# Moving one small TensorE transpose ahead of the second norm's transposes in a two-layer attention and FFN kernel

## The chip, the cores and the metric

The kernel runs on one core of a Trainium2 chip. The metric is the device time of one execution in microseconds, taken as the median of several runs. A profile shows one execution instruction by instruction. The core has five engines that run side by side and meet by semaphores: TensorE (PE, with its weight loads listed as PEld), VectorE (DVE), ScalarE (ACT), GpSimd (POOL) and SyncE (SP), which issues most of the DMAs here.

## What is computed

Two layers, each an attention to a short context followed by an FFN, with a residual around each of the four blocks. Cut to what matters:

```
x = x + L0_xattn(layernorm(x), ctx)   # 16 heads of 16; then relu(out @ W1 + b1) @ W2 + b2
x = x + L0_ffn(layernorm(x))          # top-2 of 8 experts: one shared wi/wo, a rank-16 term per expert
x = x + L1_xattn(layernorm(x), ctx)   # one head of 256
x = x + L1_ffn(layernorm(x))          # x @ weight.T + pooled(x) @ disha
```

x is 2 x 1024 x 256, ctx is 2 x 64 x 192, all in float32. The softmax of the first attention is taken with a maximum per row and head: scores minus the row's maximum, then exp.

## The kernel before, in words

The 2048 rows of x are cut into 8 blocks of 256 rows, two tiles of 128 each. The program is a pipeline of one body per block, and each engine's list is written out by hand in the same order of bodies: in a body the engine works on the attention of block a, on the FFN of block f = a - 1, on the second layer of block c = a - 2, and on the first steps (norm, queries, row maxima) of block h = a + 1. Each engine works its list in order; semaphores are the only ties between lists. After the last body come a drain and an end for what is left of the last two blocks.

Most products are made of three passes of two-part numbers (high times high, low times high, high times low), which the tiles with _h and _l hold.

The names that matter here:

- `a_row_scores(h, t)` (TensorE, L388) makes the scores of one tile, and `row_max` (VectorE, L1189) takes each head's maximum of them into `mx`, 64 columns for both tiles; it raises the semaphore mx.
- `a_max_transposes(h)` (TensorE, L397) turns `mx` into the PSUM bank `P_(1)`, as one transpose with a 128 x 64 weight load. It waits for mx, and for x1, since `first_residual` reads that bank before it. `maxima(h)` (ScalarE, L890) copies the result into rows of `stack` by two instructions, and the score matmuls of the next body (L411) read them.
- `transposes(2, a, ...)` (TensorE, L356) turns the second norm's `xn`: two transposes for each of the two tiles, each pair behind a wait for that tile's ln2_xh, which ScalarE's `normalise` (L858) raises. `high` (ScalarE, L863) and `low` (VectorE, L1163) split the result into xtf_h and xtf_l.
- `f_out` (TensorE, L341 with `wo`) is the last product of the FFN of block f: its high parts are issued ahead of the transposes, its low products (16 matmuls that read hid_l) behind them. `second_residual` (VectorE, L1260) waits for it.
- `f_gate` (TensorE, L341 with `ga`) makes the gate and the rank terms of block a from xtf_h and xtf_l; `c_turn` (L528) transposes x for the third norm.

In ScalarE's list the order is `normalise(2, a)`, `high(2, a)`, `maxima(h)`, `high(3, f)`. In VectorE's it is `row_max(h, 0)`, `first_residual(a)` and its statistics, `fourth_residual(c)`, `row_max(h, 1)`, `low(2, a)`, `second_residual(f)`.

Of the kernel before, what the change touches and what calls it, by code (L numbers as in the profile page):

```python
# [60 lines left out]
def build(nc, io):  # L61
# [163 lines left out]
    with block:  # L225
# [97 lines left out]
        def _(pe):  # L323
# [67 lines left out]
            def a_max_transposes(b):  # L391
                pe.wait_ge(S("mx"), (b + 1) * NT)
                if b > 0:
                    pe.wait_ge(S("x1"), b)
                if b == 0:
                    pe.wait_ge(S("consts"), 2)
                nc.tensor.transpose(P_(1)[0:NT * MXW, 0:P], mx[:, :], ident).then_inc(S("mxT_ps"), 1)  # L397

            def a_scores(b, d):

                if d == 0:
                    if b % BPB == 0:
                        pe.wait_ge(S(f"ks{b // BPB}"), 16 * 3)
                        pe.wait_ge(S("ks_ind"), b // BPB + 1)
                    for r in range(3):
                        pe.wait_ge(S(f"qstack{r}"), (b + 1) * 16 * GPC)
                    pe.wait_ge(S("mstack"), (b + 1) * NT)
                if d >= 2:
                    pe.wait_ge(S("ex"), b * DPAIRS + d - 1)
                for k in range(2):  # L410
                    last = mm(S_(d % 2)[:, k * T:(k + 1) * T], KS[:, b // BPB * PAIRS + 2 * d + k, :],  # L411
                              QS[:, 2 * d + k, :], start=True, stop=True)
                last.then_inc(S("sc"), 1)

            def a_attend(b, m):

                if m == 0 and b % BPB == 0:
                    pe.wait_ge(S("v0_ready"), b // BPB + 1)
                    pe.wait_ge(S("ld_kept"), 16)
                at = b // BPB * D  # L420
                for d in (2 * m, 2 * m + 1):
                    pe.wait_ge(S("ex"), b * DPAIRS + d + 1)
                    for c in (2 * d, 2 * d + 1):
                        rows = slice(PW * (c % GPC), PW * (c % GPC) + PW)
                        mm(P_(m)[rows, 0:T], v0[:, at + c * PW:at + (c + 1) * PW], EX[:, c, :], start=True, stop=True)  # L425
                        last = mm(P_(m)[rows, T:2 * T], ones_pair, EX[:, c, :], start=True, stop=True)  # L426
                last.then_inc(S("pv"), 1)
# [35 lines left out]
            def f_lora_transposes(b):  # L463
                pe.wait_ge(S("am"), b + 1)
                for k in range(2 * NT):
                    last = nc.tensor.transpose(P_(0)[:, k * P:(k + 1) * P], am[:, k * P:(k + 1) * P], ident)  # L466
                last.then_inc(S("amT"), 1)
# [26 lines left out]
            def f_first(b, u, bank=None):  # L494
                if u == 0:
                    if b == 0:
                        pe.wait_ge(S("lo_wp"), 3)
                    pe.wait_ge(S("atl"), b + 1)
                f_lora(b, u, 0, "first_ps", bank)

            def f_second(b, u, bank=None):

                pe.wait_ge(S("r1"), b * NDF + u + 1)
                f_lora(b, u, 1, "second_ps", bank)
# [30 lines left out]
            def c_scores(b, t):  # L535

                if t == 0:
                    if b == 0:
                        pe.wait_ge(S("gw_l"), 1)
                    split_in(3, b)  # L540
                three(T_(t)[:, 0:SY], x_of(XTC, t * P, P), folded_weights(b), range(KC)).then_inc(S("sc1_ps"), 1)

            def c_transpose(b):

                pe.wait_ge(S("y"), (b + 1) * NT)
                pe.wait_ge(S("ex1"), b + 1)
                nc.tensor.transpose(T_(1)[:, 0:P], sc1[:, :], ident).then_inc(S("ex1T"), 1)
# [21 lines left out]
            def fold_means():  # L569

                pe.wait_ge(S("consts"), 1)
                pe.wait_ge(S("wc_sum"), 1)
                for c in range(KC):
                    last = mm(T_(1)[:, 0:GW], avg[:, 0:1].broadcast_to([P, P]), GWR[:, c, :], start=c == 0,
                              stop=c == KC - 1)
                last.then_inc(S("gw_mean"), 1)
# [99 lines left out]
            def filler(bank, count):  # L676
                for _ in range(count):
                    mm(bank[:, 0:T], zeros[:, 0:P], zeros[:, :], start=True, stop=True)  # L678
# [40 lines left out]
            def body(a, f, c, h):  # L719
                A_, F_, C_, H_ = (v is not None for v in (a, f, c, h))  # L720
                if A_:
                    a_scores(a, 0)
                    a_scores(a, 1)
                if F_:
                    f_lora_transposes(f)
                if f == 0:
                    fold_means()
                if C_:
                    c_scores(c, 0)
                    c_scores(c, 1)  # L730
                if C_:
                    f_first(f, 0)
                    a_scores(a, 2)
                    f_first(f, 1)
                    a_scores(a, 3)
                    f_second(f, 0)
                    a_attend(a, 0)
                    a_attend(a, 1)
                    f_second(f, 1)
                    c_transpose(c)  # L740
                    f_base(f, 2)
                    f_first(f, 2)
                    c_attend(c)
                    f_base(f, 3)
                else:
                    if F_:
                        f_first(f, 0)
                        f_first(f, 1)
                    a_scores(a, 2)
                    if a == 0:  # L750
                        filler(I_(0), 2)
                    a_attend(a, 0)
                    if F_:
                        f_second(f, 0)
                    if F_:
                        f_second(f, 1)
                    a_scores(a, 3)
                    if F_:
                        f_base(f, 2)
                    a_attend(a, 1)  # L760
                    if F_:
                        f_first(f, 2)
                        f_base(f, 3)
                if F_:
                    f_second(f, 2)
                    f_first(f, 3)
                if a == 0:
                    values1()
                    pe.wait_ge(S("v0"), BATCH)
                    transposes(1, h, T_(1))  # L770
                    filler(I_(0), 3)
                if A_:
                    a_hidden(a, 0)
                if f == 0:
                    pe.wait_ge(S("gw"), 1)
                    transposes(1, h, T_(1))
                if A_:
                    a_hidden(a, 1)
                if H_:
                    a_queries(h)  # L780
                if f == 0:
                    fold_values()
                if F_:
                    f_second(f, 3)
                if A_:
                    a_out(a, 0)
                if H_:
                    a_row_scores(h, 0)
                if A_:
                    a_out(a, 1)  # L790
                if F_:
                    f_out(f, 0, low=False)
                if H_:
                    a_row_scores(h, 1)
                if F_:
                    f_out(f, 1, low=False)
                if a == 0:
                    constant_row()
                    keys1()
                if C_:  # L800
                    pe.wait_ge(S("z"), (c + 1) * NT)
                if A_:
                    transposes(2, a, T_(1))
                if a == 0:
                    folded_keys()
                if F_:
                    f_out(f, 0, high=False)
                    f_out(f, 1, high=False)
                if H_:
                    a_max_transposes(h)  # L810
                if A_:
                    f_gate(a, h)
                    if a == 0:
                        pe.wait_ge(S("v1"), 1)
                        pe.wait_ge(S("gb"), 1)
                        fold_turn()
                    if F_:
                        if f == 0:
                            pe.wait_ge(S("vv_l"), 2)
                        c_turn(f)  # L820
                    f_base(a, 0)
                    f_base(a, 1)
                elif F_:
                    c_turn(f)
# [944 lines left out]
```

## Time and profile before

| what | value |
|---|---|
| median of 3 runs | 321.34 us (321.0 to 322.16) |
| the profiled execution | 321.65 us, of which the span of the trace is 319.60 |
| TensorE busy | 308.2 us, 96% of the span |
| VectorE, ScalarE, GpSimd busy | 234.0, 169.6, 160.2 us |
| granted TensorE clock | 0.99 of full on the mean |

An instruction's row in the timeline has its start in us from the span's beginning, its length, the engine and line, the operation with the names of its tiles (written <- read) and a count where several are merged; in brackets stands the idle time of the engine just ahead of it and what ended it. The end of a matmul is modelled; the weight loads (PEld) show more plainly where TensorE really stood.

### The profile page before, as it was taken

The numbers are of one execution on the slowest core, as the hardware profiler recorded it, in microseconds if no ns is written. First come the engines' busy times: TensorE is split into PE (matmuls) and PEld (weight loads), VectorE is DVE, ScalarE is ACT, GpSimd is POOL, SyncE is SP. The second block draws the span as 40 slices with busy tenths as digits, with TensorE's granted clock in tenths as the row PEclk, the third lists the DMA queues.
The fourth block names the chain that finished last, engine by engine and source line by source line (L and its number), as shares of the span: only waits on it lengthen the run. The fifth ranks groups of instructions, "written<-read, shape, count | busy, mean of one in ns | idle before, by whom it ended". The sixth has DMA issues, their size and how long they took to land.

```text
span 319.6 us, 6467 instructions
## 1 busy us (share of the span) xinstructions
PE 308.2 (96%) x2469; PEld 282.1 (88%) x2469; DVE 234.0 (73%) x648; ACT 169.6 (53%) x346; POOL 160.2 (50%) x155
## 2 busy tenths in 40 slices
PE   8989999999999999999999999999999999999982
PEld 6758897998989998999989998999899989999961
DVE  3966775967886877867796689678878779356666
ACT  4357655772675347545647367635753574434520
POOL 1664773794065805572286407560557144713561
PEclk9999999999999999999999999999999999999996
DMA  7599730014101340114020422033012200000000
GB/s 256 153 241 371 194 81 2 0 27 95 47 2 19 74 126 0 18 45 121 35 19 17 91 92 15 4 91 109 0 18 61 73 2 2 2 12 23 0 33 33
DMA packets 16861, 20.80 MB, mean 65 GB/s; under 512 B 3104, under 2 KB 12832, under 8 KB 16576
## 3 DMA queue, kind: packets, MB, share of 16 engines
q1 hardware_dynamic: 14800, 16.97, 20.3%
q10 hardware_dynamic: 2032, 3.44, 3.0%
q8 instruction: 19, 0.31, 0.5%
q14 instruction: 10, 0.08, 0.1%
HBM read 11.48 MB, written 2.63 MB: 44 GB/s over the span
## 4 chain that ended last, share of the span: by engine, by line
PE 82%; DVE 7%; ACT 5%; SPq 2%; POOL 1%; DMA 1%; issue 1%; DVEq 0%; POOLq 0%
PE psI L332 14%; PE psI L490 14%; PE psP L341 11%; PE psI L341 10%; PE psS L341 6%; PE psT L332 4%; PE psP L425 3%; PE psS L411 2%; PE psP L426 2%; PE psT L557 2%; PE psT L356 2%; PE psS L388 2%; PE psP L654 1%; PE psS L332 1%; PE psP L678 1%; PE psP L466 1%
## 5 line engine op out<-in xcount | busy, mean ns | idle before, releaser
L1554 POOL TENSOR_TENSOR rs<-ve,mhalf 128x2 f32<-128x2 f32 x30 | 21.9, 729 | 97.7 <-DVE ve L1159 97.7
L1573 POOL TENSOR_TENSOR hid_l<-r,hid_h 128x512 fp32r<-128x512 f32 x32 | 42.2, 1331 | 16.8 <-ACT hid_h L932 16.8
L927 ACT ACTIVATE r<-psI,first 128x256 f32<-128x256 f32 x60 | 25.1, 474 | 19.9 <-PE psI L490 19.9
L490 PE MATMUL psI<-at_h,lb_h 128*128 128x256 f32 x120 | 35.0, 292 | 0.1
L1252 DVE SCALAR_TENSOR_TENSOR r<-psI,nbi,r 128x256 f32<-128x256 f32 x60 | 26.1, 477 | 11.5 <-PE psI L490 11.5
L490 PE MATMUL psI<-at_l,lb_h 128*128 128x256 f32 x120 | 33.8, 282 | 0.0
L490 PE MATMUL psI<-at_h,lb_l 128*128 128x256 f32 x120 | 33.7, 281 | 0.0
L1567 POOL TENSOR_TENSOR hs_l<-hs,hs_h 128x512 fp32r<-128x512 f32 x16 | 20.8, 1305 | 22.0 <-ACT hs_h L912 21.2
L1193 DVE RECIPROCAL rec<-psP 128x256 f32<-128x256 f32 x16 | 28.1, 1754 | 2.7 <-PE psP L426 2.7
L858 ACT ACTIVATE xn<-xmid,nmr,rs 128x256 f32<-128x256 f32 x16 | 8.8, 594 | 38.0 <-POOL nmr L1558 38.0
L896 ACT ACTIVATE ex<-psS 128x512 f32<-128x512 f32 x32 | 18.3, 598 | 17.8 <-PE psS L411 17.7
L490 PEld LDWEIGHTS psI<-at_h,lb_h 128*128 128x128 f32 x120 | 22.6, 188 | 4.0 <-issue 3.6
L332 PE MATMUL psI<-xtf_h,wi_h 128*128 128x256 f32 x120 | 25.9, 298 | 0.0
L332 PE MATMUL psI<-xtf_h,wi_l 128*128 128x256 f32 x120 | 24.0, 282 | 0.0
L332 PE MATMUL psI<-xtf_l,wi_h 128*128 128x256 f32 x120 | 24.0, 281 | 0.0
L890 ACT ACTIVATE stack<-psP 16x1024 fp32r<-16x1024 f32 x16 | 16.2, 1014 | 13.0 <-PE psP L397 12.8
L932 ACT ACTIVATE hid_h<-r 128x512 fp32r<-128x512 f32 x32 | 19.6, 629 | 6.0 <-DVE r L1252 6.0
L490 PEld LDWEIGHTS psI<-at_h,lb_l 128*128 128x128 f32 x120 | 22.6, 189 | 0.0
L490 PEld LDWEIGHTS psI<-at_l,lb_h 128*128 128x128 f32 x120 | 22.6, 188 | 0.0
L332 PEld LDWEIGHTS psI<-xtf_h,wi_h 128*128 128x128 f32 x120 | 18.3, 189 | 2.4 <-issue 2.2
L332 PEld LDWEIGHTS psI<-xtf_h,wi_l 128*128 128x128 f32 x120 | 18.4, 188 | 0.0
L332 PEld LDWEIGHTS psI<-xtf_l,wi_h 128*128 128x128 f32 x120 | 18.4, 188 | 0.0
(274 smaller groups left out, 869.7 us busy)
## 6 DMA issues: line engine op xcount, KB each, us to landing
stack<-qu_h SPq DMA_DIRECT2D x60, 64.0 KB, 2.0
xin<-in_x SPq DMA_DIRECT2D x8, 256.0 KB, 2.9
stack<-qu_l SPq DMA_DIRECT2D x30, 64.0 KB, 2.0
out<-x ACTq DMA_DIRECT2D x7, 256.0 KB, 2.0
xn<-in_xt SPq DMA_DIRECT2D x5, 256.0 KB, 3.0
raw_wi<-in_wi SPq DMA_DIRECT2D x1, 1024.0 KB, 8.5
raw_wo<-in_wo SPq DMA_DIRECT2D x1, 1024.0 KB, 10.9
kv<-in_kv SPq DMA_DIRECT2D x2, 384.0 KB, 5.4
```

The source lines that it names most:

```text
L332: last = mm(out, lhs(a, c), rhs(b, c), start=start and q == 0 and k == 0, stop=stop and q == 2 and k == n - 1, **kw)
L341: last = mm(out, lhs(a, c), rhs(b, c), start=start and (a, b) == pairs[0] and i == 0 and k == 0, stop=stop and k == len(chunks) - 1, skip_ ...
L490: last = mm(bank[:, k * T:(k + 1) * T], (WH, WL)[x]["lb"][:, 0, f * P:(f + 1) * P], AT[y][:, which, :], start=False, stop=q == 2, skip_gro ...
L890: A(QS[3 * PW:SROWS, :, t * P:(t + 1) * P], P_(1)[t * MXW:t * MXW + HEADS, 0:P].unsqueeze(1).broadcast_to([HEADS, PAIRS, P]), ACT.Identity ...
L896: A(EX[:, 2 * d:2 * d + 2, :], S_(d % 2).rearrange("p (k n) -> p k n", k=2), ACT.Exp, scale=SCALE).then_inc(S("ex"), 1)
L927: last = A(R1[:, f, :], bank[:, k * T:(k + 1) * T], ACT.Relu, bias=cols[:, BI + f:BI + f + 1])
L932: A(HH[:, 2 * u:2 * u + 2, :], R1[:, 2 * u:2 * u + 2, :], ACT.Identity).then_inc(S("hidh"), 1)
L1193: V.reciprocal(REC[:, m, :], P_(m)[:, T:2 * T]).then_inc(S("rec"), 1)
L1252: last = V.scalar_tensor_tensor(out=R1[:, f, :], in0=bank[:, k * T:(k + 1) * T], scalar=nbi[:, f:f + 1], in1=R1[:, f, :], op0=MAX, op1=ADD)
L1554: G_.tensor_tensor(rs[:, :], ve[:, :], mhalf[:, :], ALU.pow).then_inc(S(f"ln{j}_rs"), 1)
L1567: G_.tensor_tensor(HS[1][:, two, :], HS32[:, two, :], as32(HS[0][:, two, :]), ALU.subtract).then_inc(S("hsl"), 1)
L1573: G_.tensor_tensor(HL[:, two, :], R1[:, two, :], as32(HH[:, two, :]), ALU.subtract).then_inc(S("hidl"), 1)
```

## The change

The call of `a_max_transposes(h)` moves up in TensorE's body, from behind the low products of `f_out` to directly ahead of `transposes(2, a, ...)`. No instruction is added or removed, and the other engines' lists are the same.

```diff
                 if C_:
                     pe.wait_ge(S("z"), (c + 1) * NT)
+                if H_:
+                    a_max_transposes(h)
                 if A_:
                     transposes(2, a, T_(1))
                 if a == 0:
...
                 if F_:
                     f_out(f, 0, high=False)
                     f_out(f, 1, high=False)
-                if H_:
-                    a_max_transposes(h)
                 if A_:
                     f_gate(a, h)
```

TensorE in a middle body, from the last high products of `f_out` to the gate matmuls. The semaphores that an instruction waits for stand in brackets; z tells that the second layer of block c has left the bank which the transposes write. Before:

```order
L341 MATMUL psI<-wo_l,hid_h 128x256 x8
L356 MATMUL psT<-first,xn 128x128 [waits ln2_xh,z]
L356 MATMUL psT<-first,xn 128x128
L356 MATMUL psT<-first,xn 128x128 [waits ln2_xh]
L356 MATMUL psT<-first,xn 128x128
L341 MATMUL psI<-wo_h,hid_l 128x256 [waits hidl,hidh]
L341 MATMUL psI<-wo_h,hid_l 128x256 x7
L341 MATMUL psI<-wo_h,hid_l 128x256 [waits hidl]
L341 MATMUL psI<-wo_h,hid_l 128x256 x7
L397 MATMUL psP<-first,mx 64x128 [waits x1,mx]
L341 MATMUL psP<-ga_h,xtf_h 128x136 [waits ln2_h,ql]
L341 MATMUL psP<-ga_h,xtf_h 128x136 x3
```

TensorE at the same place now:

```order
L341 MATMUL psI<-wo_l,hid_h 128x256 x8
L397 MATMUL psP<-first,mx 64x128 [waits x1,mx,z]
L356 MATMUL psT<-first,xn 128x128 [waits ln2_xh]
L356 MATMUL psT<-first,xn 128x128
L356 MATMUL psT<-first,xn 128x128 [waits ln2_xh]
L356 MATMUL psT<-first,xn 128x128
L341 MATMUL psI<-wo_h,hid_l 128x256 [waits hidl,hidh]
L341 MATMUL psI<-wo_h,hid_l 128x256 x7
L341 MATMUL psI<-wo_h,hid_l 128x256 [waits hidl]
L341 MATMUL psI<-wo_h,hid_l 128x256 x7
L341 MATMUL psP<-ga_h,xtf_h 128x136 [waits ln2_h,ql]
L341 MATMUL psP<-ga_h,xtf_h 128x136 x3
```

The transpose of the maxima has gone up past 20 matmuls, with its waits for x1 and mx, and has taken over the wait for z.

TensorE in the first body (a = 0), which has no FFN block; there the transpose goes past the transposes of the norm and the products of `folded_keys` (L640, L644), by which the second layer's keys are prepared:

```order
 L615 MATMUL psT<-raw_wo,first 128x256 x8
 L623 MATMUL psI<-a_58,kv_60 128x128 x4
+L397 MATMUL psP<-first,mx 64x128
 L356 MATMUL psT<-first,xn 128x128 x4
 L640 MATMUL psT<-kt_67,passing 128x128 x4
 L644 MATMUL psI<-kt_67,first 128x128 x2
-L397 MATMUL psP<-first,mx 64x128
 L341 MATMUL psP<-ga_h,xtf_h 128x136 x4
 L341 MATMUL psP<-ga_l,xtf_h 128x136 x4
```

It stands ahead of the norm's four transposes now. The seven bodies that have a following block all have such a move; the last body has none.

## Rows read from the trace of the kernel before

**Rows 1.** The page: busy time of TensorE, and the chain that ended last.

```profile
PE 308.2 (96%) x2469; PEld 282.1 (88%) x2469; DVE 234.0 (73%) x648; ACT 169.6 (53%) x346; POOL 160.2 (50%) x155
...
PE 82%; DVE 7%; ACT 5%; SPq 2%; POOL 1%; DMA 1%; issue 1%; DVEq 0%; POOLq 0%
```

**Rows 2.** Busy time by stage; two of the five middle turns.

```profile
core 0: us, PE busy (x) PEld busy (x) DVE busy (x) ACT busy (x) POOL busy (x), PEclk, DMA share, GB/s
...
114.30:148.50 34.20, 34.20 (x294) 32.30 (x293) 26.35 (x77) 19.16 (x40) 17.09 (x17) 1.00 0.21 53
...
216.95:251.15 34.20, 34.20 (x294) 32.31 (x293) 26.35 (x77) 19.16 (x40) 17.08 (x17) 1.00 0.20 50
```

**Rows 3.** TensorE: one turn's weight loads, L397 by its line, and the run's waits.

```profile
179.12 1.02 PEld L341 LDWEIGHTS psI<-wo_l,hid_h 128*128 128x128 f32 x8
180.12 0.21 PEld L356 LDWEIGHTS psT<-first,xn 128*128 128x128 f32 x2
180.55 0.20 PEld L356 LDWEIGHTS psT<-first,xn 128*128 128x128 f32 x2 [0.22 <-ACT xn L858]
180.72 1.98 PEld L341 LDWEIGHTS psI<-wo_h,hid_l 128*128 128x128 f32 x16
182.65 0.11 PEld L397 LDWEIGHTS psP<-first,mx 128*64 128x64 f32 x1
182.75 0.52 PEld L341 LDWEIGHTS psP<-ga_h,xtf_h 128*128 128x128 f32 x4
...
L397 PE MATMUL psP<-first,mx x8: 270/270/299, 15.4 to 251.2; 128*64 128x128 f32 x8
...
PEld psT L356 <- ACT xn L858: 2.3, 9, 0.4
```

**Rows 4.** The same turn on VectorE and ScalarE.

```profile
178.86 1.22 DVE L1189 TENSOR_REDUCE mx<-psS 128x16 f32<-128x1024 f32 x1
...
179.41 1.09 ACT L858 ACTIVATE xn<-xmid,nmr,rs 128x256 f32<-128x256 f32 x2 [4.96 <-POOL nmr L1558]
181.03 0.60 ACT L863 ACTIVATE xtf_h<-psT 128x512 fp32r<-128x512 f32 x1 [0.53 <-PE psT L356]
183.05 2.06 ACT L890 ACTIVATE stack<-psP 16x1024 fp32r<-16x1024 f32 x2 [1.43 <-PE psP L397]
185.13 0.60 ACT L863 ACTIVATE xtc_h<-psT 128x512 fp32r<-128x512 f32 x1
```

**Rows 5.** The program's start: row_max and the first L397 behind it.

```profile
14.11 1.22 DVE L1189 TENSOR_REDUCE mx<-psI 128x16 f32<-128x1024 f32 x1
...
15.38 0.11 PEld L397 LDWEIGHTS psP<-first,mx 128*64 128x64 f32 x1 [0.66 <-DVE mx L1189]
```

**Rows 6.** Weight loads of the first and second body, and the second's row_max.

```profile
42.47 0.97 PEld L640 LDWEIGHTS psT<-kt,passing 128*128 128x128 f32 x8 [0.35 <-DVE kt L1499]
...
43.80 0.11 PEld L397 LDWEIGHTS psP<-first,mx 128*64 128x64 f32 x1
43.91 0.53 PEld L341 LDWEIGHTS psP<-ga_h,xtf_h 128*128 128x128 f32 x4
...
77.41 0.20 PEld L356 LDWEIGHTS psT<-first,xn 128*128 128x128 f32 x2 [0.43 <-ACT xn L858]
77.90 0.20 PEld L356 LDWEIGHTS psT<-first,xn 128*128 128x128 f32 x2 [0.29 <-ACT xn L858]
...
75.59 1.22 DVE L1189 TENSOR_REDUCE mx<-psS 128x16 f32<-128x1024 f32 x1
```

**Rows 7.** Behind the change: VectorE's chain and the weight loads that need it.

```profile
182.94 0.88 DVE L1260 SCALAR_TENSOR_TENSOR x<-psI,gate,xg 128x256 f32<-128x256 f32 x2 [0.60 <-PE psI L341]
...
187.27 0.68 DVE L1163 TENSOR_TENSOR xtc_l<-psT,xtc_h 128x512 fp32r<-128x512 f32 x1
...
184.11 0.42 PEld L528 LDWEIGHTS psT<-first,x 128*128 128x128 f32 x4
...
187.34 0.55 PEld L411 LDWEIGHTS psS<-stack,ks 112*128 112x128 f32 x4
...
188.27 0.30 PEld L332 LDWEIGHTS psT<-gw_h,xtc_h 128*128 128x128 f32 x2
```

**Rows 8.** A stop of the weight loads that is put down to issue.

```profile
194.75 0.19 PEld L490 LDWEIGHTS psI<-at_h,lb_h 128*128 128x128 f32 x1 [0.41 <-issue]
```

## Prediction, made before the changed kernel was run

> **What bounds the kernel now.** I read four views in this order: the busy shares and the chain that ended last, the busy time by stage, the weight loads in order of time around the change, and then the same stretch on the two engines that TensorE waits for there.
>
> The page puts TensorE at 308.2 us busy of a 319.6 us span, and 82% of the chain that ended last is TensorE's own work [rows 1]. By stage this is sharper: in the five middle turns of the loop TensorE is busy for the whole turn (34.20 of 34.20 us, at full granted clock), while VectorE has 26.35 us of work, ScalarE 19.16 and GpSimd 17.1 [rows 2]. So the kernel is a row of TensorE instructions with hardly a hole, and an edit is worth what it does to the holes that remain. A matmul's end is modelled in the profile, so I look for holes in the weight loads, which go ahead of each matmul: an idle time there is a real stop.
>
> In the turn from 178 to 183 us there is one such stop near the change. The two weight loads of the first norm tile (L356) follow the high products at 180.12 without a gap; the two of the second tile stand idle for 0.22 us until 180.55, released by ScalarE's xn; then the low products run from 180.72 to 182.65, the transpose of the row maxima (L397) takes the place from 182.65 to 182.75, and the gate matmuls begin at 182.75 [rows 3]. The stop is ScalarE's: the second xn ends at 179.41 + 1.09 = 180.50, and its release arrives 0.05 us later [rows 4]. The whole run has 2.3 us of it in nine waits [rows 3]; the five middle turns show 0.22 to 0.23 us each.
>
> **What the change takes away.** Behind the low products stood one 64-column weight load and one matmul. From 182.65 to 182.75 that is 0.10 us of TensorE's row, and nothing hides it: no idle time stands ahead of the gate matmuls [rows 3]. The first body has it too, 43.80 to 43.91 [rows 6]. What the gate matmuls need is long there: ScalarE's xtf_h ends at 181.03 + 0.60 = 181.63 [rows 4]. So they move up by 0.10 us.
>
> **What it adds.** The same 0.10 us stands ahead of the first tile's transposes. They reach TensorE at 180.12, and the second tile cannot go before 180.55. Two first-tile loads take 0.21 us [rows 3], so 0.22 us were empty there and 0.10 us fit: L397 at about 180.14, the first tile at 180.24 to 180.45, the second at 180.55 as before. The low products, ScalarE's xtf_h and VectorE's residual that follows then stand where they stood. The cover is that 0.22 us; if it were gone, the 0.10 us would be paid here instead of behind the low products, and the sum would be nothing.
>
> **The wait that moves.** L397 waits for mx (the second row_max), for x1, and now for z, which stood at the transposes before. x1 and z come from earlier VectorE instructions than the second row_max, so mx is the last. It ends at 178.86 + 1.22 = 180.08 [rows 4]. How long a VectorE release takes to L397 the start of the program shows, where TensorE really waited for it: row_max ended at 14.11 + 1.22 = 15.33 and L397's load started at 15.38, so 0.05 us [rows 5]. That gives 180.13, against an arrival at 180.12: the wait costs 0.01 to 0.02 us, and there is room. L397 may start up to 180.24 (0.10 + 0.21 us ahead of 180.55) with the full gain, and up to 180.34 before the gain is spent. Behind the waiting L397 stand the four transposes, behind them ScalarE's xtf_h and VectorE's xtf_l, then the low products; they are what a late mx would hold.
>
> **ScalarE.** Its order does not change: xtf_h, the two copies of the maxima (2.06 us), xtc_h. The copies waited 1.43 us for L397 [rows 4]; now L397 is done when xtf_h ends at 181.63, so they run from there to about 183.7 instead of 183.05 to 185.11. Then xtc_h waits for the third norm's transposes instead of for ScalarE, and starts some 0.5 us before its 185.13. Nobody gains by it: xtc_l on VectorE follows am and starts at 187.27 without idling, and the score matmuls that need the copied maxima load at 187.34, also without idling [rows 7]. I count this at zero, with the bounds zero and a few hundredths.
>
> **Is the 0.10 us kept further on?** After the gate matmuls TensorE runs 0.10 us ahead of VectorE's chain, which still hangs on the low products. Two places decide: the third norm's transposes, loaded at 184.11, need x, ready at 182.94 + 0.88 = 183.82; and the scores of the third norm, loaded at 188.27, need xtc_l, ready at 187.27 + 0.68 = 187.95 [rows 7]. With 0.05 us for the release the margins are 0.24 and 0.27 us. Both outlast 0.10 us. The next turn's work starts from TensorE again, so the gain is kept and adds up.
>
> **First, second and last body.** In the first body the transposes are followed by a stop of 0.35 us on VectorE's kt [rows 6], which takes in 0.11 us of a moved L397; row_max is done long before. In the second body the first tile itself waits 0.43 us and the second 0.29 us [rows 6]; row_max ends at 75.59 + 1.22 = 76.81, so L397 fits into the first of these stops. The last body has no following block and no L397, nor has the drain.
>
> **The sum.** First body 0.11, second 0.10, five middle turns 5 x 0.10: 0.71 us, taken as 0.7. The profiled execution took 321.65 us (span 319.60 and 2.05 around it), 0.31 above the median of 321.34. It becomes 320.95, and the median becomes 320.64; I say 320.7.
>
> **Rivals.**
> *Nothing is gained (321.3).* L397 reaches TensorE late enough that the empty 0.22 us no longer covers it, from a start at 180.34 on; or VectorE's chain takes the 0.10 us back at xtc_l. For it: mx clears within 0.02 us of TensorE's arrival in every middle turn, so any extra delay counts at once. Against it: 0.10 us of room, and 0.24 to 0.27 us of margin downstream. A partial loss lies between 320.7 and 321.3.
> *The wait becomes a stop, and it is slower (322.3).* Before, TensorE's sequencer found both waits ahead of the first tile long satisfied; now it meets one that clears as it arrives, and what follows must be issued anew. The trace has stops put down to issue, 0.41 us ahead of L490 in each turn [rows 8]. With that price L397 starts at 180.55, the first tile at 180.65, the second at 180.86, the low products 0.31 us late; less 0.10 that is 0.21 a turn, 1.05 in five. The first body loses 0.41 + 0.11 - 0.35 - 0.11 = 0.06, the second still gains 0.10: 1.0 us in all. It decides from a start of L397 at 180.34. Against it: the second tile's own wait, of the same kind, resumes 0.05 us after xn ends [rows 3, 4], and the score matmuls, with waits for three qstack and mstack ahead of them, show no stop at all [rows 7]. The Trainium skill (Perfetto Trace Analysis, Identifying Dependency Chains) says that an instruction which waits for several engines may get separate semaphore instructions ahead of it; L397 has three semaphores where it had two, and by that rule one more such step would stand behind the mx wait.
> *Each transpose holds TensorE for its listed duration (322.0).* L397's matmul is listed with 0.27 us [rows 3]. If that were its share of the row, L397 and the first tile would take 3 x 0.27 = 0.81 us from 180.14 and hold the second tile until 180.95, 0.40 late against 0.27 saved: 0.13 a turn, 0.65 in five. Against it: the step from L397's load to the next is 0.10 us, and the two loads of a pair take 0.21 [rows 3], so the duration is a latency and not a pitch. The Trainium skill (TensorE: Matmul & The Clock Gate, Part 4: PE-mode transpose) gives about 275 ns for a transpose inside a kernel, which the listed 0.27 us agrees with.
> *A larger gain (under 319.7).* It would need 0.23 us a turn, more than the whole stop at xn, which ScalarE sets and the change leaves. I see no mechanism.
>
> **How the numbers follow.** Full gain 0.67, nothing or a part 0.18, the stop 0.11, the listed duration 0.02, larger gain 0.02. The runs of before lie between 321.0 and 322.16, so each case has some 0.4 us either way: full gain 320.2 to 321.1, no gain up to 321.7. The range 320.2 to 321.7 holds the first two cases and leaves out the rest. A measurement of this kernel tells 0.5% from no change, which is 1.6 us; the forecast of 0.7 us is below that, and so are the slower rivals' 0.65 and 1.0 us, unless the stop is half as long again. So: faster 0.03, same 0.94, slower 0.03.
>
> **What would show it.** In the changed profile, in each middle turn: L397's load at about the arrival of the first tile with at most 0.05 us of idle ahead of it; the second tile's stop on xn down from 0.22 to about 0.10 us; the low products some 0.6 us behind the last high product's load, as now; the gate matmuls directly behind them; a turn of 34.10 instead of 34.20 us; ScalarE's copies of the maxima right behind xtf_h. The forecast is wrong if L397 shows a stop over 0.2 us on mx, if the second tile is no longer released by xn, or if a new stop stands ahead of the third norm's transposes or scores.

## The result and the profile after

The changed kernel takes 320.80 us (median of 19 runs, 320.24 to 321.67) against 321.62 for the kernel before on the same chips (19 runs). The ratio is 0.9969, with a 95% interval of 0.9957 to 0.9981: 1.0 us less, between 0.6 and 1.4. The forecast was 320.7 us and 0.7 us less, with a chance of 0.94 that the change would be within 0.5%. It is 0.3%, and 0.7 us lies inside the interval; the trace has 0.96 us, so the size was taken somewhat too small.

The turn shows it directly. The weight loads of the changed kernel, the stretch of [rows 3]:

```profile
179.12 1.02 PEld L341 LDWEIGHTS psI<-wo_l,hid_h 128*128 128x128 f32 x8
180.15 0.11 PEld L397 LDWEIGHTS psP<-first,mx 128*64 128x64 f32 x1
180.19 0.57 PEld L356 LDWEIGHTS psT<-first,xn 128*128 128x128 f32 x4
180.73 1.97 PEld L341 LDWEIGHTS psI<-wo_h,hid_l 128*128 128x128 f32 x16
182.62 0.53 PEld L341 LDWEIGHTS psP<-ga_h,xtf_h 128*128 128x128 f32 x4
...
183.99 0.42 PEld L528 LDWEIGHTS psT<-first,x 128*128 128x128 f32 x4
...
180.30 0.40 PEld L356 LDWEIGHTS psT<-first,xn 128*128 128x128 f32 x2
...
180.56 0.20 PEld L356 LDWEIGHTS psT<-first,xn 128*128 128x128 f32 x2
```

The two profiles happen to stand at the same place here, so the numbers can be laid side by side: the high products' loads begin at 179.12 in both. L397 loads at 180.15, the first tile at 180.19 and 180.30, the second at 180.56 (180.55 before), the low products begin at 180.73 (180.72 before). So L397 has vanished into the stop. The last two rows are parts of the third one: the middle two of its four loads, and the last two. A single load lasts 0.14 us (180.30 + 0.40 - 180.56), so the first tile's second load ends at 180.44, and the stop is down to 0.12 us. The gate matmuls begin at 182.62 instead of 182.75 [rows 3].

ScalarE and VectorE, against [rows 4] and [rows 7]:

```profile
179.41 1.09 ACT L858 ACTIVATE xn<-xmid,nmr,rs 128x256 f32<-128x256 f32 x2 [4.96 <-POOL nmr L1558]
181.03 0.60 ACT L863 ACTIVATE xtf_h<-psT 128x512 fp32r<-128x512 f32 x1 [0.53 <-PE psT L356]
181.66 2.06 ACT L890 ACTIVATE stack<-psP 16x1024 fp32r<-16x1024 f32 x2
184.68 0.60 ACT L863 ACTIVATE xtc_h<-psT 128x512 fp32r<-128x512 f32 x1 [0.97 <-PE psT L528]
...
182.94 0.88 DVE L1260 SCALAR_TENSOR_TENSOR x<-psI,gate,xg 128x256 f32<-128x256 f32 x2 [0.58 <-PE psI L341]
187.25 0.68 DVE L1163 TENSOR_TENSOR xtc_l<-psT,xtc_h 128x512 fp32r<-128x512 f32 x1
```

The copies of the maxima moved up by 1.39 us, to the end of xtf_h, and xtc_h by 0.45. VectorE's chain stayed where it was, within 0.02 us.

By stage, against [rows 2], each stretch a whole turn:

```profile
113.66:147.73 34.07, 34.07 (x295) 32.27 (x293) 26.33 (x78) 19.27 (x41) 17.12 (x17) 1.00 0.21 51
147.73:181.80 34.07, 34.07 (x295) 32.27 (x294) 26.34 (x78) 19.28 (x41) 17.14 (x17) 1.00 0.21 50
```

From gate matmuls to gate matmuls a middle turn is 34.08 us on the mean of four; before it was 34.22. The first body:

```profile
42.17 0.11 PEld L397 LDWEIGHTS psP<-first,mx 128*64 128x64 f32 x1
42.28 0.47 PEld L356 LDWEIGHTS psT<-first,xn 128*128 128x128 f32 x4
43.00 0.97 PEld L640 LDWEIGHTS psT<-kt,passing 128*128 128x128 f32 x8 [0.25 <-DVE kt L1499]
```

The stop on kt is 0.25 instead of 0.35 us [rows 6]. From the end of this stop to the last body's second tile pair (281.44 now, 281.87 before) the changed kernel needs 0.96 us less, which fits the 1.0 of the runs. The spans of the two profiles differ by only 0.1 us (319.5 against 319.6), since two parts that the change does not touch took longer in this execution. The stop on kt ends 0.53 us later than before; the program's first L397 is already late (16.12 us against 15.38 [rows 5]). And the end behind the last body takes 0.25 us more, with a mean granted clock of 0.62 of full from 310 us on, against 0.67.

### The profile page after: what moved, and what is told of

Its sections match the earlier page's. It is cut to its first block, busy times and chain, and to the rows that moved or that the text cites. A ratio compares the mean times of both kernels' runs of the same rounds, so it can differ in the third digit from the quotient of the medians.

```text
span 319.5 us, 6462 instructions
## 1 busy us (share of the span) xinstructions
PE 307.6 (96%) x2469; PEld 281.6 (88%) x2469; DVE 233.1 (73%) x648; ACT 170.4 (53%) x346; POOL 161.4 (51%) x155
## 4 chain that ended last, share of the span: by engine, by line
PE 82%; DVE 6%; ACT 5%; DMA 2%; POOL 2%; SPq 2%; issue 1%; DVEq 0%; POOLq 0%
PE psI L332 14%; PE psI L490 14%; PE psP L341 11%; PE psI L341 10%; PE psS L341 6%; PE psT L332 4%; PE psP L425 3%; PE psS L411 2%; PE psP L426 2%; PE psT L557 2%; PE psT L356 2%; PE psS L388 2%; PE psP L654 1%; DMA xin<-in_x 1%; PE psS L332 1%; PE psP L466 1%
```

## The experiments

L397's slot is what it adds to TensorE's row of work: the distance between its neighbours with it, less the distance without it. The cover is a stop in which that slot costs nothing. The question was whether the gain is L397's slot and the cover is the stop at xn, and what else the change moved: the wait for mx and ScalarE's copies. All edits are against the changed kernel. "Turn" is the mean distance of the gate matmuls over four middle turns; ratios are to the kernel before on the same chip.

| kernel | ratio (95%) | turn, us |
|---|---|---|
| before | 1 | 34.22 |
| changed | 0.9969 (0.9957 to 0.9981) | 34.08 |
| L397 between the tile pairs | 0.9975 (0.9960 to 0.9990) | 34.08 |
| L397 behind the transposes | 0.9992 (0.9976 to 1.0008) | 34.19 |
| no L397 in the bodies | 0.9974 (0.9962 to 0.9987) | 34.10 |
| four times L397 | 1.0018 (1.0002 to 1.0034) | 34.30 |
| mx later by one instruction | 1.0009 (0.9987 to 1.0031) | 34.32 |
| mx later by two | 1.0064 (1.0039 to 1.0088) | 34.67 |
| copies behind xtc_h | 1.0033 (1.0009 to 1.0056) | 34.34 |
| copies at their old time | 0.9959 (0.9943 to 0.9975) | 34.08 |
| four low products ahead | 0.9938 (0.9913 to 0.9962), again 0.9947 (0.9928 to 0.9965) | 33.98, 33.97 |
| eight low products ahead | 0.9964 (0.9948 to 0.9981) | 34.16 |
| changed, again | 0.9972 (0.9963 to 0.9981) | 34.09 |

### Where in the stop

```diff
 def transposes(j, b, bank, between=None):
     for t in range(NT):
+        if t == 1 and between is not None:
+            between()
...
-if H_:
-    a_max_transposes(h)
 if A_:
-    transposes(2, a, T_(1))
+    transposes(2, a, T_(1), (lambda: a_max_transposes(h)) if H_ else None)
```

> L397 goes between the two tile pairs of the second norm's transposes, straight into the stop at xn, so that a late mx could no longer hold the first pair. Cover theory (the slot of L397 vanishes into the stop at xn, wherever in it): first pair at 180.12 us as in the kernel before, L397 at about 180.34, second pair at 180.55 to 180.57, a turn of 34.07 us as in the changed kernel; 0.9 to 1.0 us below the kernel before, ratio 0.997. Rival (L397 ahead of the first pair costs something by its wait for mx): 0.1 to 0.3 us faster than the changed kernel.

The weight loads (L397 is listed as L399, L356 as L358 in this kernel):

```profile
179.34 0.20 PEld L358 LDWEIGHTS psT<-first,xn 128*128 128x128 f32 x2
179.50 0.11 PEld L399 LDWEIGHTS psP<-first,mx 128*64 128x64 f32 x1
179.76 0.20 PEld L358 LDWEIGHTS psT<-first,xn 128*128 128x128 f32 x2 [0.15 <-ACT xn L858]
179.94 1.97 PEld L341 LDWEIGHTS psI<-wo_h,hid_l 128*128 128x128 f32 x16
```

From the first transpose to the low products it is 0.60 us, as in the kernel before, and the turn is that of the changed kernel. It makes no difference where in the stop L397 sits, so its wait for mx ahead of the first pair costs nothing that can be seen.

### Outside the stop

```diff
-if H_:
-    a_max_transposes(h)
 if A_:
     transposes(2, a, T_(1))
+if H_:
+    a_max_transposes(h)
```

> L397 goes directly behind the transposes and ahead of the low products: no longer between low products and gate matmuls, but outside the stop at xn. Cover theory: the stop at xn is 0.22 us again and L397's slot stands in TensorE's row once more, 0.10 to 0.14 us a turn; within 0.3 us of the kernel before, ratio 0.999 to 1.000. Rival (the place behind the low products was the bad one, or ScalarE's earlier copies of the maxima bring the gain): as the changed kernel, 0.9 us below, ratio 0.997.

```profile
180.00 0.20 PEld L356 LDWEIGHTS psT<-first,xn 128*128 128x128 f32 x2
180.43 0.20 PEld L356 LDWEIGHTS psT<-first,xn 128*128 128x128 f32 x2 [0.23 <-ACT xn L858]
180.59 0.11 PEld L397 LDWEIGHTS psP<-first,mx 128*64 128x64 f32 x1
180.70 1.96 PEld L341 LDWEIGHTS psI<-wo_h,hid_l 128*128 128x128 f32 x16
```

The stop is back at 0.23 us, the low products come 0.27 us behind the second pair instead of 0.17 [rows 3], and nearly the whole gain is gone: 34.19 us a turn. L397 stands 0.16 us behind the second pair's first load instead of 0.41 us ahead of it, and ScalarE's copies are early here too (from 181.52 us, right behind xtf_h); what is missing is the cover alone. The slot is 0.10 us here, by the distance of the second pair and the low products. A turn is 0.03 us below the kernel before.

### Without L397, and with four

The first edit takes L397 out of the bodies, and ScalarE's wait for it with it; the maxima of the later blocks then never reach the stack, and the scores are computed with other numbers in their place. The second edit replaces the one transpose by four.

```diff
-if H_:
-    a_max_transposes(h)
...
-act.wait_ge(S("mxT_ps"), b + 1)
+if b == 0:
+    act.wait_ge(S("mxT_ps"), 1)
```

> Left out: L397 in all seven bodies, and ScalarE's wait for it, so that the maxima of later blocks are not subtracted rightly. Cover theory: in the changed kernel nothing of L397 is left on TensorE's row, so leaving it out gives the same time as the changed kernel, ratio 0.997, with the stop at xn back at 0.22 us and turns of 34.07 us. Rival (half of its cost is still paid in its new place): another 0.5 us or more below, ratio 0.995.

```profile
179.35 0.21 PEld L356 LDWEIGHTS psT<-first,xn 128*128 128x128 f32 x2
179.78 0.20 PEld L356 LDWEIGHTS psT<-first,xn 128*128 128x128 f32 x2 [0.22 <-ACT xn L856]
```

Leaving L397 out gives 34.10 us a turn, the stop is 0.22 us again, and the ratio is that of the changed kernel. In the changed kernel nothing of L397 is left on the path. This also measures the slot in its old place: 34.22 - 34.10 = 0.12 us a turn.

```diff
+for _ in range(3 if b > 0 else 0):
+    nc.tensor.transpose(P_(1)[0:NT * MXW, 0:P], mx[:, :], ident)
 nc.tensor.transpose(P_(1)[0:NT * MXW, 0:P], mx[:, :], ident).then_inc(S("mxT_ps"), 1)
```

> Four transposes of the maxima one behind the other in the new place instead of one (the same result four times), from the second body's following block on. Cover theory with a pitch of 0.11 us: the first is hidden and 0.12 us of the stop are left, so three more put the second pair 3 x 0.11 - 0.12 = 0.2 us later in each of five middle turns; the second body's stop of 0.38 us takes them in; the first body pays 0.1: 1.1 us above the changed kernel, about level with the kernel before, ratio 1.000. If each held TensorE for its listed 0.27 us: 3 x 0.27 - 0.12 = 0.69 us a turn, 3.5 us above the changed kernel, ratio 1.008.

```profile
180.16 0.26 PEld L398 LDWEIGHTS psP<-first,mx 128*64 128x64 f32 x3
180.41 0.11 PEld L399 LDWEIGHTS psP<-first,mx 128*64 128x64 f32 x1
180.52 0.47 PEld L356 LDWEIGHTS psT<-first,xn 128*128 128x128 f32 x4
180.96 1.98 PEld L341 LDWEIGHTS psI<-wo_h,hid_l 128*128 128x128 f32 x16
```

Four take the stop away wholly and push the low products back; a turn is 0.22 us above the changed kernel, against 0.2 expected by a step of 0.11 us and 0.69 by the listed 0.27. The step counts, not the listed duration. By the ratios the kernel is 1.6 us above the changed one, where 1.1 was expected; the intervals leave room for both.

### A late mx

One or two sums of zeros that nobody reads, ahead of the second row_max in the middle turns:

```diff
+if C_ and H_:
+    for k in range(1):   # 2 in the second kernel
+        V.tensor_tensor(v1t[:, k * T:(k + 1) * T], zeros[:, :], zeros[:, :], ADD)
 if H_:
     row_max(h, 1)
```

> One VectorE instruction that nobody needs (128x256, sum of two tiles of zeros) goes ahead of the second row_max in the five middle turns, so that mx comes later by its pitch, which by the 128x256 TENSOR_TENSOR of the kernel before is 0.34 us. The changed kernel has L397 at 180.15 us and could have the second pair 0.25 us behind it. Cover theory: L397 stands idle on mx and starts 0.34 us later, the second pair 0.16 us late; a turn of 34.23 instead of 34.07 us, five of them 0.8 us above the changed kernel, ratio to the kernel before 0.9995. Rival (a real wait costs a new issue of 0.41 us on top): 0.5 us a turn, 2.6 to 2.9 us above the changed kernel, ratio 1.006.

> Two such instructions, mx later by 0.68 us. Cover theory: the second pair 0.50 us late, a turn of 34.57 us, five of them 2.5 us above the changed kernel, ratio to the kernel before 1.005. Rival (new issue on top): 0.9 us a turn, 4.5 us above the changed kernel, ratio 1.011. If mx held nothing: as the changed kernel, ratio 0.997.

With one:

```profile
178.59 1.02 PEld L341 LDWEIGHTS psI<-wo_l,hid_h 128*128 128x128 f32 x8
179.96 0.11 PEld L397 LDWEIGHTS psP<-first,mx 128*64 128x64 f32 x1 [0.34 <-issue]
179.99 0.47 PEld L356 LDWEIGHTS psT<-first,xn 128*128 128x128 f32 x4
180.42 1.96 PEld L341 LDWEIGHTS psI<-wo_h,hid_l 128*128 128x128 f32 x16
...
178.66 1.22 DVE L1189 TENSOR_REDUCE mx<-psS 128x16 f32<-128x1024 f32 x1
```

With two:

```profile
181.65 0.11 PEld L397 LDWEIGHTS psP<-first,mx 128*64 128x64 f32 x1 [0.68 <-issue]
...
180.35 1.22 DVE L1189 TENSOR_REDUCE mx<-psS 128x16 f32<-128x1024 f32 x1
```

The wait is real and holds TensorE for 0.34 and 0.68 us; the profile puts it down to issue, but it moves with mx. The trace has it elsewhere, in a semaphore instruction of its own ahead of L397 (L394). Its times in ns, shortest, median and longest, are here for the kernel before, the changed kernel, and the two late ones:

```profile
L394 PEldq EVENT_SEMAPHORE  x7: 51/51/51, 42.5 to 249.3; - x7
L394 PEldq EVENT_SEMAPHORE  x7: 51/2277/2280, 39.2 to 246.0; - x7
L394 PEldq EVENT_SEMAPHORE  x7: 51/2612/2617, 38.2 to 245.9; - x7
L394 PEldq EVENT_SEMAPHORE  x7: 51/2950/2951, 38.9 to 248.0; - x7
```

Before, it found its semaphore raised; in the changed kernel it stands waiting while the high products run, and it grows by 0.34 and 0.67 us with the late mx. A turn grows by 0.24 and 0.59 us over the changed kernel: the delay, less some 0.1 us of room, with no further stop behind it. That is 0.08 and 0.09 us more than expected: the room was taken too large. The slower rival's 0.41 us for a new issue does not exist here. The rows also give the release, the time from the end of row_max to L397's load: row_max ends at 178.66 + 1.22 = 179.88 and at 181.57, and L397 loads 0.08 us later in both.

### ScalarE's copies

```diff
-if H_:
-    maxima(h)
 if F_:
     high(3, f, XTC, T_(0))
+if H_:
+    maxima(h)
```

> The changed kernel with ScalarE's two copies of the maxima put behind the high part of the third norm (xtc_h), so that ScalarE gives the copies no earlier than in the kernel before, by about a microsecond later still. Cover theory (ScalarE's earlier copies bring nothing): as the changed kernel, turns of 34.07 us, ratio 0.997, unless the score matmuls then wait for the copies. Rival (part of the gain comes from the copies): back by 0.3 us or more, ratio 0.998 to 1.000.

```profile
184.79 0.42 PEld L528 LDWEIGHTS psT<-first,x 128*128 128x128 f32 x4
188.28 0.53 PEld L411 LDWEIGHTS psS<-stack,ks 112*128 112x128 f32 x4 [0.19 <-issue]
...
186.12 2.05 ACT L890 ACTIVATE stack<-psP 16x1024 fp32r<-16x1024 f32 x2
```

Here the copies come later than in the kernel before: they end at 188.17 us and the score matmuls wait for them, 0.26 us a turn. It shows a limit, not what the earlier copies are worth. The second try holds them only until their old time:

```diff
+if H_ and F_:
+    act.wait_ge(S("x2_ps"), f + 1)
 if H_:
     maxima(h)
```

> The changed kernel, with ScalarE's copies of the maxima held until the low products are done (a wait for x2_ps), which is when they started in the kernel before, 183.05 us. Cover theory (the copies were early for nothing): turns of 34.07 us and no stop ahead of the score matmuls, as the changed kernel, ratio 0.997. Rival (early copies carry part of the gain): turns of 34.12 to 34.2 us, ratio 0.998 or more.

```profile
180.92 0.60 ACT L863 ACTIVATE xtf_h<-psT 128x512 fp32r<-128x512 f32 x1 [0.53 <-PE psT L356]
182.82 2.06 ACT L890 ACTIVATE stack<-psP 16x1024 fp32r<-16x1024 f32 x2 [1.30 <-PE psI L341]
```

The copies wait 1.30 us, as long as in the kernel before but for a tenth [rows 4], and the turn stays at 34.08 us. Early copies bring nothing.

### A version that beats both

If the stop at xn is what is left to fill, work that is ready belongs into it: the first four low products go ahead of L397 and the transposes.

```diff
+if F_:
+    f_out(f, 0, high=False, ks=range(0, 4))
 if H_:
     a_max_transposes(h)
 if A_:
     transposes(2, a, T_(1))
...
 if F_:
-    f_out(f, 0, high=False)
+    f_out(f, 0, high=False, ks=range(4, NFF))
     f_out(f, 1, high=False)
```

> A version that may beat both: four of the sixteen low products go ahead of L397 and the transposes, 0.48 us of work, so that both tiles of xn are ready when the transposes reach TensorE. Cover theory: no stop at xn in any body, L397's slot stands in the row with 0.11 us again; a middle turn of 33.97 to 34.0 us, 0.1 us below the changed kernel, 0.5 in five; in the second body the two stops of 0.38 and 0.29 us shrink by 0.48, in the last the two of 0.44 and 0.23 us by as much; 1.4 us below the changed kernel, 2.4 below the kernel before, ratio 0.9925. Rival (the later transposes make xtf_h, xtf_l or VectorE's residual late, a new stop ahead of the gate matmuls or the third norm's transposes): at or above the changed kernel, ratio 0.997 or more.

```profile
179.64 0.55 PEld L341 LDWEIGHTS psI<-wo_h,hid_l 128*128 128x128 f32 x4
180.13 0.11 PEld L397 LDWEIGHTS psP<-first,mx 128*64 128x64 f32 x1
180.23 0.47 PEld L356 LDWEIGHTS psT<-first,xn 128*128 128x128 f32 x4
180.67 1.50 PEld L341 LDWEIGHTS psI<-wo_h,hid_l 128*128 128x128 f32 x12
...
81.52 0.42 PEld L528 LDWEIGHTS psT<-first,x 128*128 128x128 f32 x4 [0.28 <-issue]
```

No stop is left at the transposes of the middle turns, and the turn is 33.98 us. In the second body a new one of 0.28 us stands ahead of the third norm's transposes (last row) and gives a part back. The middle turns are the smaller half of the gain. From one body's gate matmuls to the next one's, against the changed kernel, it is 0.50 us less into the second body, 0.23 more into the third, 0.10 less in each of the four turns of the table, and 0.46 less into the last body. In the second and the last body both tiles had a stop to fill. That is 1.1 us in all, less than the 1.4 that was expected, and the ratio to the kernel before came out at 0.9938, not at 0.9925. It was run again beside the changed kernel:

> The version with four low products ahead of L397 and the transposes once more, beside the changed kernel: turns of 33.98 us, 1.0 to 1.4 us below the changed kernel, ratio to the kernel before 0.993 to 0.994.

> The changed kernel itself, beside the version with four low products on the same chip: turns of 34.07 us, ratio to the kernel before 0.997.

On the same chip the medians were 319.73 and 320.75 us, 1.0 us apart, at the lower end of what was expected; the intervals of the two ratios just touch (0.9965 and 0.9963), and ten of the twelve runs lie below the fastest one of the changed kernel (320.39).

With all eight low products of the first tile ahead:

> Eight instead of four low products ahead of L397 and the transposes, 0.95 us of work. If only the stop at xn counted: as with four, turns of 33.98 us, and up to 0.4 us less in the second and last body, ratio 0.993. By VectorE's chain: xtf_l comes 0.48 us later than with four, 182.1 to 182.8 against the residual x that would start at 182.41, so x is ready at about 183.75 where the third norm's transposes reach TensorE at 183.46: a new stop of 0.3 us a turn, turns of 34.2 to 34.3 us, ratio 0.998 to 1.000.

```profile
183.35 0.47 PEld L356 LDWEIGHTS psT<-first,xn 128*128 128x128 f32 x4
186.26 0.42 PEld L528 LDWEIGHTS psT<-first,x 128*128 128x128 f32 x4
...
185.34 0.86 DVE L1261 SCALAR_TENSOR_TENSOR x<-psI,gate,xg 128x256 f32<-128x256 f32 x2
```

x ends at 186.20 and its transposes load at 186.26: VectorE's chain has become the limit there. Ahead of it the gate matmuls are late already, by 0.08 us: they load at 184.81, and the xtf_h that they need ends at 184.70. The turn is 34.16 us, 0.18 above the version with four (0.2 to 0.3 were expected), and the ratio came out lower than expected, 0.996 against 0.998 to 1.000. From the first gate matmuls to the last body's this kernel takes 0.1 us more than the changed one, as its median does on the same chip (320.89 against 320.75 us): what it loses in the turns it gains into the second body (0.56 us) and into the last (0.42).

## Why the prediction was right, and where its size was off

**The bound** held: TensorE without a hole, and an edit worth what it does to the holes.

**What it adds** held, but for one number. L397 was expected at 180.14, the first tile at 180.24 to 180.45, the second unmoved at 180.55; L397 came at 180.15 and the second tile at 180.56, while the first tile came at 180.19, 0.05 us earlier than said. That the cover is the stop at xn is shown by L397 just behind it (gain gone) and by no L397 at all (no more gain).

**What the change takes away** is the term that was mis-sized. It was taken as the 0.10 us between L397's load and the gate's [rows 3]. The neighbours tell it better, the last low product's load and the gate's; here is the former, before and now:

```profile
182.51 0.19 PEld L341 LDWEIGHTS psI<-wo_h,hid_l 128*128 128x128 f32 x1
...
182.50 0.19 PEld L341 LDWEIGHTS psI<-wo_h,hid_l 128*128 128x128 f32 x1
```

The gate's load stood 0.24 us behind it (182.75) and stands 0.12 us behind it now (182.62), so the slot was 0.12 us, as leaving L397 out says too. The 0.02 us that the prediction missed lie ahead of L397's load, not behind it. Five turns at 0.12 us are 0.6, and with 0.21 for the first two bodies 0.8 us. The trace gives 0.96, and the runs 1.0 (0.6 to 1.4). The rest, some 0.02 us a turn, lies between the gate matmuls and the next second tile pair; the same kernel in another execution shows about half of it (a turn of 34.09 us). No run shows which instruction it comes from.

**The wait that moves** held in kind. The 0.05 us for the release, taken from the program's start [rows 5], was 0.07 here (row_max ends at 180.08, L397 loads at 180.15). So L397 loads 0.03 us later than the first tile did before, instead of 0.01 to 0.02. The wait itself is longer: in the second body, where mx was there long before, L397 loads 0.13 us behind the last high product's load, here 0.20 us (179.96 to 180.15). The extra is covered. Beyond the room it costs what it is late, as the two late runs show.

**ScalarE at zero** held: with the copies back at their old time nothing changes. **The margins downstream** held: no new stop ahead of the third norm's transposes or scores in the middle turns. In the version with eight low products the first of these margins runs out, at the place that was named.

**The rivals.** The stop with a new issue is refuted: a real wait of 0.34 us ends without a further one. Nor did the third semaphore, raised by VectorE like the other two, bring one more semaphore instruction: the one ahead of L397 (L394) was there before, and only its wait has changed. The listed duration is refuted by the four transposes. "Nothing gained" is outside the interval, which is 0.12% either way: the runs resolve more than the 0.5% that the prediction allowed them.

## What to carry to other kernels

On an engine without idle time, as TensorE here, a small instruction was free only inside a stop that something else sets. Find the stop, check that the instruction's own inputs are ready by then, and move it there. Price the slot that it leaves from its neighbours' distance with and without it (0.12 us here), not from its own load to the next (0.10). If the stop is then still open, fill it with work that is ready, until the engine behind it becomes the limit; count the stops of the first and last turns too.

## What the runs showed of the hardware that was not expected

The slot of one small transpose was 0.12 us behind the low products and 0.10 us behind a pair of transposes, and from its load to the next one it was 0.04 us in its new place (180.15 to 180.19), where it had waited; its matmul is listed with 0.27 us.

A release from VectorE reached L397 0.05 us after row_max at the program's start and 0.07 us in the loop of the changed kernel. There the wait for mx stands in the semaphore instruction L394, which in the trace ends at 180.13 us, 0.05 us after row_max's 180.08; the load follows 0.02 us later. So a wait on a semaphore can be listed as issue, as in the two late runs.
